# Two layers of graph message passing, one core: layer 1's destination one-hots from rows stored in tile order, and the identity product of four tiles as one matmul

## Chip, cores and metric

The kernel runs on 1 core of one Trainium2 chip. The metric is device time in microseconds, from the first to the last instruction of an execution.

## The reference

There are 6250 nodes with 128 features, and 106250 edges, sorted by destination, with 128 features each. Both layers gather node rows by `src` and sum messages by `dst`.

```python
# layer 0
msg = concat([x[src], edge_attr]) @ W_msg.T + b_msg
h   = segment_sum(msg, dst) / max(deg, 1)
x   = layernorm(x + relu(concat([x, h]) @ W_app.T + b_app))
# layer 1
h   = relu(concat([x[src], x[dst]]) @ W1 + b1)
w   = sigmoid(h @ W2 + b2)[:, 0]
att = x + segment_sum(w[:, None] * x[src], dst)
x   = layernorm(x + (layernorm(att) * gamma + beta))
```

## The kernel before, in words

Edges are cut into G = 104 groups of 1024, and a group into 8 tiles of 128: edge 8p + j of a group lies on partition p in tile j. Because the edges are sorted, the destinations of a group fall into a window of 128 nodes that begins at `base[g]`. The prologue works out these bases and checks that every group fits its window; all engines then branch on the result (the fallback for groups that do not fit, `general`, is not taken with these inputs).

Prologue. `dst_nat` holds a group's 1024 destinations on one partition (104 partitions). L266 subtracts the base and writes `rel_nat` in bf16, which SyncE stores in DRAM as `rel_rows` (L230), a row of 1024 per group, in the order of the edges.

Layer 0. For each group GpSimd issues 8 indirect DMAs (`gather_x`, L204) that bring `x[src]`, 512 bytes a row, into a ring of 4 slots. DVE builds the one-hots S of the destinations (L652), TensorE sums `x[src]` and the edge features by destination (L688) into PSUM, and DVE adds the windows up (L558). For each pair of blocks of 121 nodes the dense part runs in between, and stores two tables: `table`, with a node's new x and its product P with the upper half of W1, 1024 bytes a row; and `q_parts`, the product Q with the lower half of W1, in three bf16 parts.

Layer 1. For each group g, in slot u = g mod 4:
- SyncE loads the source indices, then broadcasts the group's row of `rel_rows` to 128 partitions (`rel_bc`, L771), then loads the window of `q_parts` (`q_win`, L756).
- GpSimd waits for the indices and for agg1 of group g - 4 (which frees the slot), and issues 8 indirect DMAs (L798) that gather 128 rows of `table` each into `ring`: x in the even 128 columns, P in the odd ones.
- DVE (`one_hots`, L827) builds ST, the one-hots with the window's node on the partition and the edge along the free axis: `rel_bc` is compared with the partition's number. Since `rel_bc` is in the order of the edges (8p + j) and ST is used tile by tile (j, then p), it is written through a view that steps by 128 elements. In DVE's order, this stands one group ahead of the rest.
- TensorE (`pre_activation`) waits for the gathers, `q_win` and ST, and computes P[src] + Q[dst] for each tile in a quarter of a PSUM bank: the identity times P (L891, f32), then ST times the three parts of Q (L893, bf16).
- DVE takes relu and the dot product with W2 (L569), ScalarE the sigmoid (L575), DVE weights the one-hots S (L856), and TensorE (`summed`, L904) sums the weighted x[src] by destination, one group later, which raises agg1. DVE adds the window to `acc_x` (L558).
- Every fourth group TensorE turns a finished block (L513), and DVE normalises it (L521 to L352).

The order on each engine is written out by hand: three turns of four groups unrolled, then a loop over turns. The lines that matter here are the one-hot of L827 and the order of `pre_activation`:

```python
nc.vector.tensor_scalar(ST[:, u, :, :].rearrange("w j p -> w p j"),
                        rel_bc[:, u, :].rearrange("w (p j) -> w p j", j=TILES),
                        iota_p[:, 0:1], None, ALU.is_equal).then_inc(st_ready, 1)
```

Of the kernel before, what the change touches and what calls it, by code (L numbers as in the profile page):

```python
# [26 lines left out]
ALU = mybir.AluOpType  # L27
# [3 lines left out]
E, N, D = 106250, 6250, 128  # L31
P = 128
TILES = 8
GE = P * TILES
# [44 lines left out]
def build(nc, x, src, dst, edge, w_msg, b_msg, w_app, b_app, w1, b1, w2, b2, gamma, beta, out):  # L79
# [11 lines left out]
    with ctx:  # L91
# [119 lines left out]
        with pro as block:  # L211
# [34 lines left out]
            def _(dve):  # L246
# [16 lines left out]
                dve.wait_ge(dve_pro, 2)  # L263
                nc.vector.tensor_scalar(base[:, :], low[:, :], float(BASE_MAX), None, ALU.min).then_inc(dve_pro, 1)
                dve.wait_ge(dve_pro, 3)
                nc.vector.tensor_scalar(rel_nat[:, :], dst_f[:, :], base[:, 0:1], None, ALU.subtract).then_inc(dve_pro, 1)  # L266
                nc.vector.tensor_scalar(base_l[:, :], ones[0:G, :], base[:, 0:1], None, ALU.mult)
                nc.vector.tensor_tensor(spread[:, :], high[:, :], base[:, :], ALU.subtract)
                nc.vector.tensor_tensor(fits[:, 1:2], low[:, :], floor[:, :], ALU.is_ge).then_inc(dve_pro, 1)
# [308 lines left out]
        def windowed():  # L578
# [234 lines left out]
            def dve_layer1(dve):  # L813
# [8 lines left out]
                def one_hots(i, u):  # L822
                    g = SLOTS * i + u
                    dve.wait_ge(row_in[u], DMA * (i + 1))
                    if there(i - 1):
                        dve.wait_ge(h_done, 2 * (g - SLOTS + 1))
                    nc.vector.tensor_scalar(ST[:, u, :, :].rearrange("w j p -> w p j"),  # L827
                                            rel_bc[:, u, :].rearrange("w (p j) -> w p j", j=TILES),
                                            iota_p[:, 0:1], None, ALU.is_equal).then_inc(st_ready, 1)

                def step(i, u):
# [48 lines left out]
            def pe_layer1(pe):  # L880
                def pre_activation(i, u):

                    g = SLOTS * i + u
                    pe.wait_ge(gath1[u], TILES * DMA * (i + 1))
                    pe.wait_ge(q_in[u], DMA * (i + 1))
                    pe.wait_ge(st_ready, g + 1)
                    if there(g - 2):
                        pe.wait_ge(dot_done, g - 1)
                    for j in range(TILES):
                        cols = ps4[2 * (u % 2) + j // 4][:, (j % 4) * D:(j % 4 + 1) * D]  # L890
                        nc.tensor.matmul(cols, ident[:, :], ring[:, u, (2 * j + 1) * D:(2 * j + 2) * D], start=True, stop=False)  # L891
                        for k in range(3):
                            last = nc.tensor.matmul(cols, ST[:, u, j, :], q_win[:, u, k * D:(k + 1) * D],  # L893
                                                    start=False, stop=k == 2)
                        if j % 4 == 3:
                            last.then_inc(h_done, 1)

                def summed(i, u):
                    g = SLOTS * i + u
# [338 lines left out]
```

## Time and profile before

| | |
|---|---|
| median of 3 runs | 2362.16 us (2362.8, 2352.63, 2362.16) |
| profiled execution, span | 2362.9 us |
| busy: GpSimd | 1780.2 us (75%) |
| busy: TensorE matmul | 1595.6 us (68%) |
| busy: DVE | 1550.6 us (66%) |
| busy: ScalarE | 119.4 us (5%) |
| mean granted TensorE clock | 0.787 of full |
| moved by DMA | 279.26 MB, 118 GB/s |

The span is that of one profiled execution, the runs are timed by themselves; the two agree to 0.1 us with the slowest run. The busy shares are averages over two layers: layer 0 lasts to about 1067 us, layer 1's gathers run from 1094.8 to 2327.2 us, and the last 36 us finish the last groups and blocks. A busy share says how much an engine works, not whether others wait for it; that is in the waits.

### The profile page before, as it was taken

The numbers are of one execution on the slowest core, as the hardware profiler recorded it, in microseconds if no ns is written. First come the engines' busy times: TensorE is split into PE (matmuls) and PEld (weight loads), VectorE is DVE, ScalarE is ACT, GpSimd is POOL, SyncE is SP. The second block draws the span as 40 slices with busy tenths as digits, with TensorE's granted clock in tenths as the row PEclk, the third lists the DMA queues.
The fourth block names the chain that finished last, engine by engine and source line by source line (L and its number), as shares of the span: only waits on it lengthen the run. The fifth ranks groups of instructions, "written<-read, shape, count | busy, mean of one in ns | idle before, by whom it ended". The sixth has DMA issues, their size and how long they took to land.

```text
span 2362.9 us, 38679 instructions
## 1 busy us (share of the span) xinstructions
PE 1595.6 (68%) x10412; PEld 1417.3 (60%) x10412; DVE 1550.6 (66%) x5926; ACT 119.4 (5%) x320; POOL 1780.2 (75%) x1672
## 2 busy tenths in 40 slices
PE   4777877776787778674666666666666666666664
PEld 3666666665566667563565656565655656665654
DVE  6566575666656665645577776777677767777776
ACT  2000000000000000000000000000000000000000
POOL 7777777777777777773777787778777777777773
PEclk9777698778877877876787777777777777777786
DMA  4334343434444333423444444444444444444441
GB/s 120 118 117 125 107 132 109 125 116 123 118 118 122 118 115 115 125 87 90 119 130 125 121 120 128 124 126 124 126 126 122 125 124 125 121 124 125 122 123 49
DMA packets 190044, 279.26 MB, mean 118 GB/s; under 512 B 78062, under 2 KB 123269, under 8 KB 190006
## 3 DMA queue, kind: packets, MB, share of 16 engines
q0 software_dynamic: 66560, 163.68, 24.4%
q1 hardware_dynamic: 103752, 100.66, 14.5%
q10 hardware_dynamic: 19693, 14.48, 2.3%
q8 instruction: 15, 0.25, 0.0%
q14 instruction: 24, 0.19, 0.0%
HBM read 263.98 MB, written 14.69 MB: 118 GB/s over the span
## 4 chain that ended last, share of the span: by engine, by line
POOL 53%; issue 19%; PE 16%; DMA 8%; DVE 1%; POOLq 0%; ACT 0%; DVEq 0%
POOL ring L204 27%; POOL ring L798 26%; PE ps L891 6%; DMA ring<-table,src_slot 5%; PE ps_agg L688 4%; PE ps L893 3%; DMA ring<-in_x_dram,src_slot 3%; PE ps_agg L904 1%; PE ps L467 0%; PE ps L469 0%; DVE S L856 0%; POOLq L314 0%; PE ps L468 0%; DMA q_parts<-q_blk 0%; DVE stats L322 0%
## 5 line engine op out<-in xcount | busy, mean ns | idle before, releaser
L798 POOL DMA_INDIRECT ring<-table,src_slot x832 | 979.0, 1177 | 286.8 <-issue 251.2
L204 POOL DMA_INDIRECT ring<-in_x_dram,src_slot x832 | 800.3, 962 | 259.3 <-issue 253.2
L891 PE MATMUL ps<-ring,ident 128*128 128x128 f32 x1664 | 524.7, 410 | 419.5 <-DMA ring<-table,src_slot 419.5
L688 PE MATMUL ps_agg<-S,ring 128*128 128x128 f32 x3328 | 526.6, 328 | 241.0 <-DMA ring<-in_x_dram,src_slot 234.3
L688 PEld LDWEIGHTS ps_agg<-S,ring 128*128 128x128 f32 x3328 | 495.5, 238 | 279.0 <-DMA ring<-in_x_dram,src_slot 253.4
L891 PEld LDWEIGHTS ps<-ring,ident 128*128 128x128 f32 x1664 | 378.6, 280 | 437.2 <-issue 394.0
L893 PE MATMUL ps<-q_win,ST 128*128 128x128 bf16 x2496 | 370.0, 274 | 0.0
L569 DVE SCALAR_TENSOR_TENSOR act_out<-ps,bcast 128x128 f32<-128x128 f32 x832 | 198.9, 298 | 229.1 <-PE ps L893 228.6
L893 PEld LDWEIGHTS ps<-q_win,ST 128*128 128x128 bf16 x2496 | 288.2, 130 | 35.3
L827 DVE TENSOR_SCALAR ST<-rel_bc,iota_p 128x1024 bf16<-128x1024 bf16 x104 | 260.6, 2509 | 0.1
L856 DVE TENSOR_SCALAR S<-iota_w,rel,weight 128x128 f32<-128x128 f32 x832 | 224.0, 357 | 5.6 <-ACT weight L575 3.8
L558 DVE TENSOR_TENSOR acc_x<-acc_x,ps_agg 128x128 f32 x208 | 59.7, 287 | 252.9 <-PE ps_agg L688 128.6
L904 PE MATMUL ps_agg<-S,ring 128*128 128x128 f32 x1664 | 210.1, 280 | 5.5 <-DVE S L856 5.5
L656 DVE TENSOR_REDUCE S_sum<-S 128x128 f32<-128x1024 f32 x104 | 197.7, 1901 | 3.6
L904 PEld LDWEIGHTS ps_agg<-S,ring 128*128 128x128 f32 x1664 | 195.6, 193 | 5.7 <-DVE S L856 5.7
L652 DVE TENSOR_SCALAR S<-iota_w,rel 128x128 f32<-128x128 f32 x832 | 177.6, 300 | 10.1 <-issue 0.2
L425 DVE TENSOR_SCALAR deg_max<-ps 121x2 f32<-121x2 f32 x26 | 4.1, 159 | 135.7 <-PE ps L417 135.7
L575 ACT ACTIVATE weight<-logit,b_col 128x8 f32<-128x8 f32 x104 | 31.3, 301 | 1150.9 <-DVE act_out L569 1150.9
L569 DVE DVE_READ_ACCUMULATOR act_out<-ps,bcast 128x1 f32 x832 | 69.3, 83 | 0.0
L479 DVE CAST q_blk<-ps 121x256 bf16<-121x256 f32 x26 | 10.9, 420 | 81.2 <-PE ps L469 81.2
L346 DVE SCALAR_TENSOR_TENSOR root<-newton,root 121x2 f32<-121x2 f32 x234 | 38.4, 164 | 8.1
L344 DVE TENSOR_TENSOR newton<-newton,root 121x2 f32<-121x2 f32 x234 | 38.2, 163 | 8.1
(112 smaller groups left out, 1038.7 us busy)
## 6 DMA issues: line engine op xcount, KB each, us to landing
ring<-in_edge_attr_dram SPq DMA_DIRECT2D x103, 512.0 KB, 3.4
rel_bc<-rel_rows SPq DMA_DIRECT2D x104, 256.0 KB, 3.4
ring<-in_x_dram,src_slot POOLq DMA_INDIRECT x832
ring<-table,src_slot POOLq DMA_INDIRECT x832
q_win<-q_parts SPq DMA_DIRECT2D x104, 96.0 KB, 2.1
table<-tab_blk ACTq DMA_DIRECT2D x26, 242.0 KB
q_parts<-q_blk ACTq DMA_DIRECT2D x26, 181.5 KB
src_slot<-in_src_dram SPq DMA_DIRECT2D x206, 4.0 KB, 1.5
```

Source lines behind the costliest of these rows:

```text
L204: nc.gpsimd.indirect_dma_start(out=ring[:, u, j * D:(j + 1) * D], out_offset=None, in_=x, in_offset=bass.IndirectOffsetOnAxis(ap=src_slot[ ...
L558: return nc.vector.tensor_tensor(into[:, bass.ds(at, W)], into[:, bass.ds(at, W)], psum_cols, ALU.add)
L569: last = nc.vector.scalar_tensor_tensor(act_out[:, j, :], cols, 0.0, w2_bc, ALU.max, ALU.mult, accum_out=logit[:, u, j:j + 1])
L652: last = nc.vector.tensor_scalar(S[:, u, j, :], iota_w[:, :], rel[:, bass.ds(TILES * g + j, 1)], None, ALU.is_equal)
L656: nc.vector.tensor_reduce(S_sum[:, u, :], S[:, u, :, :].rearrange("p j w -> p w j"), AX_X, ALU.add).then_inc(sum_ready, 1)
L688: last = nc.tensor.matmul(ps_agg[u % 2][:, at:at + W], ring[:, u, lhs_at + j * D:lhs_at + (j + 1) * D], S[:, u, j, :], start=j == 0, stop= ...
L798: nc.gpsimd.indirect_dma_start(out=ring[:, u, 2 * j * D:2 * (j + 1) * D], out_offset=None, in_=table, in_offset=bass.IndirectOffsetOnAxis( ...
L827: nc.vector.tensor_scalar(ST[:, u, :, :].rearrange("w j p -> w p j"), rel_bc[:, u, :].rearrange("w (p j) -> w p j", j=TILES), iota_p[:, 0: ...
L856: last = nc.vector.tensor_scalar(S[:, u, j, :], iota_w[:, :], rel[:, bass.ds(TILES * g + j, 1)], weight[:, u, j:j + 1], ALU.is_equal, ALU. ...
L891: nc.tensor.matmul(cols, ident[:, :], ring[:, u, (2 * j + 1) * D:(2 * j + 2) * D], start=True, stop=False)
L893: last = nc.tensor.matmul(cols, ST[:, u, j, :], q_win[:, u, k * D:(k + 1) * D], start=False, stop=k == 2)
L904: last = nc.tensor.matmul(ps_agg[u % 2][:, 0:W], ring[:, u, 2 * j * D:(2 * j + 1) * D], S[:, u, j, :], start=j == 0, stop=j == TILES - 1)
```

## The change

Two parts, both for layer 1. First, the rows of `rel_rows` are stored in the order in which ST is used: the prologue's subtraction reads the destinations in their order and writes `rel_nat` through a view that steps by 128 elements, once for all groups, and L827 then reads and writes contiguously. Second, the identity product of the four tiles of a PSUM bank is one matmul of 512 columns, whose moving operand is P of the four tiles (four runs of 128 columns, 256 apart); the twelve products with ST and Q follow, and add to the quarters.

```diff
-                nc.vector.tensor_scalar(rel_nat[:, :], dst_f[:, :], base[:, 0:1], None, ALU.subtract).then_inc(dve_pro, 1)
+                nc.vector.tensor_scalar(rel_nat[:, :].rearrange("g (j p) -> g p j", p=P),
+                                        dst_f[:, :].rearrange("g (p j) -> g p j", j=TILES),
+                                        base[:, 0:1], None, ALU.subtract).then_inc(dve_pro, 1)
...
-                    nc.vector.tensor_scalar(ST[:, u, :, :].rearrange("w j p -> w p j"),
-                                            rel_bc[:, u, :].rearrange("w (p j) -> w p j", j=TILES),
+                    nc.vector.tensor_scalar(ST[:, u, :, :].rearrange("w j p -> w (j p)"), rel_bc[:, u, :],
                                             iota_p[:, 0:1], None, ALU.is_equal).then_inc(st_ready, 1)
...
-                    for j in range(TILES):
-                        cols = ps4[2 * (u % 2) + j // 4][:, (j % 4) * D:(j % 4 + 1) * D]
-                        nc.tensor.matmul(cols, ident[:, :], ring[:, u, (2 * j + 1) * D:(2 * j + 2) * D], start=True, stop=False)
-                        for k in range(3):
-                            last = nc.tensor.matmul(cols, ST[:, u, j, :], q_win[:, u, k * D:(k + 1) * D],
-                                                    start=False, stop=k == 2)
-                        if j % 4 == 3:
-                            last.then_inc(h_done, 1)
+                    for half in range(2):
+                        bank_of = ps4[2 * (u % 2) + half]
+                        p_part = ring[:, u, half * GE:(half + 1) * GE].rearrange("p (j c) -> p j c", c=2 * D)[:, :, D:2 * D]
+                        nc.tensor.matmul(bank_of[:, :].rearrange("p (j c) -> p j c", c=D), ident[:, :], p_part,
+                                         start=True, stop=False)
+                        for j in range(4):
+                            for k in range(3):
+                                last = nc.tensor.matmul(bank_of[:, j * D:(j + 1) * D], ST[:, u, 4 * half + j, :],
+                                                        q_win[:, u, k * D:(k + 1) * D], start=False,
+                                                        stop=j == 3 and k == 2)
+                        last.then_inc(h_done, 1)
```

On TensorE, the first half of a group in layer 1 before (slot 0; `ps_0` is the first bank, L893 the products of ST and Q):

```order
L891 MATMUL ps_0<-ring,ident 128x128
L893 MATMUL ps_0<-q_win,ST 128x128 x3
L891 MATMUL ps_0<-ring,ident 128x128
L893 MATMUL ps_0<-q_win,ST 128x128 x3
L891 MATMUL ps_0<-ring,ident 128x128
L893 MATMUL ps_0<-q_win,ST 128x128 x3
L891 MATMUL ps_0<-ring,ident 128x128
L893 MATMUL ps_0<-q_win,ST 128x128 x3
L891 MATMUL ps_1<-ring,ident 128x128
```

and the whole group with the sum that follows it, of the change:

```order
L893 MATMUL ps_0<-ring,ident 128x512
L897 MATMUL ps_0<-q_win,ST 128x128 x12
L893 MATMUL ps_1<-ring,ident 128x512
L897 MATMUL ps_1<-q_win,ST 128x128 x12
L908 MATMUL ps_agg<-S,ring 128x128 x8
```

The identity products of a bank have moved ahead of all its ST products and are one instruction; the bank is handed on after its last ST product, as before.

On DVE, at the first groups of layer 1, before (ST is one-hots, L569 the dot product, L856 the weighting):

```order
L827 TENSOR_SCALAR ST<-rel_bc,iota_p 128x128x8
L862 MEMSET acc_x 128x6400
L827 TENSOR_SCALAR ST<-rel_bc,iota_p 128x128x8 x2
L569 SCALAR_TENSOR_TENSOR act_out,logit<-ps_0,bcast 128x128 x4
L569 SCALAR_TENSOR_TENSOR act_out,logit<-ps_1,bcast 128x128 x4
L856 TENSOR_SCALAR S<-iota_w,rel,weight 128x128 x8
```

and of the change:

```order
L829 TENSOR_SCALAR ST<-rel_bc,iota_p 128x1024
L863 MEMSET acc_x 128x6400
L829 TENSOR_SCALAR ST<-rel_bc,iota_p 128x1024 x2
L571 SCALAR_TENSOR_TENSOR act_out,logit<-ps_0,bcast 128x128 x4
L571 SCALAR_TENSOR_TENSOR act_out,logit<-ps_1,bcast 128x128 x4
L857 TENSOR_SCALAR S<-iota_w,rel,weight 128x128 x8
```

Nothing has moved on DVE; the one-hot's pattern is one run of 1024 instead of 128 rows of 8 with steps. In the prologue, the subtraction has gone the other way, from one run to 128 x 8.

## Rows read from the trace of the kernel before

**Rows 1.** Page: the chain of waits that ended last, shares of the span.
```profile
POOL 53%; issue 19%; PE 16%; DMA 8%; DVE 1%; POOLq 0%; ACT 0%; DVEq 0%
POOL ring L204 27%; POOL ring L798 26%; PE ps L891 6%; DMA ring<-table,src_slot 5%; PE ps_agg L688 4%; PE ps L893 3%; DMA ring<-in_x_dram,src_slot 3%; PE ps_agg L904 1%; PE ps L467 0%; PE ps L469 0%; DVE S L856 0%; POOLq L314 0%; PE ps L468
```

**Rows 2.** Groups by line, whole run: busy us, mean ns, then idle us before and its releaser.
```profile
L798 POOL DMA_INDIRECT ring<-table,src_slot x832 | 979.0, 1177 | 286.8 <-issue 251.2
L204 POOL DMA_INDIRECT ring<-in_x_dram,src_slot x832 | 800.3, 962 | 259.3 <-issue 253.2
L891 PE MATMUL ps<-ring,ident 128*128 128x128 f32 x1664 | 524.7, 410 | 419.5 <-DMA ring<-table,src_slot 419.5
...
L827 DVE TENSOR_SCALAR ST<-rel_bc,iota_p 128x1024 bf16<-128x1024 bf16 x104 | 260.6, 2509 | 0.1
...
L656 DVE TENSOR_REDUCE S_sum<-S 128x128 f32<-128x1024 f32 x104 | 197.7, 1901 | 3.6
```

**Rows 3.** Tile ring: durations of the gathers, ns min/median/max.
```profile
L204 POOL DMA_INDIRECT ring<-in_x_dram,src_slot x832: 943/947/7198, 2.6 to 1060.4; - x167
L798 POOL DMA_INDIRECT ring<-table,src_slot x832: 945/949/4584, 1094.8 to 2326.1; - x167
```

**Rows 4.** Timeline inside layer 1, all engines: start us, us, engine, line.
```profile
1806.94 2.87 POOL L798 DMA_INDIRECT ring<-table,src_slot  x1 [0.30 <-issue]
1807.19 2.50 DVE L827 TENSOR_SCALAR ST<-rel_bc,iota_p 128x1024 bf16<-128x1024 bf16 x1
...
1807.37 0.77 PE L891 MATMUL ps<-ring,ident 128*128 128x128 f32 x2 [3.38 <-DMA ring<-table,src_slot]
...
1809.10 0.74 PE L891 MATMUL ps<-ring,ident 128*128 128x128 f32 x2
...
1809.95 0.74 PE L891 MATMUL ps<-ring,ident 128*128 128x128 f32 x2
...
1812.45 0.44 PE L891 MATMUL ps<-ring,ident 128*128 128x128 f32 x2
...
1812.89 0.44 PE L891 MATMUL ps<-ring,ident 128*128 128x128 f32 x2
```

**Rows 5.** Timeline at 2079 us: the one-hot starts 0.59 us into a gather.
```profile
2079.40 3.21 POOL L798 DMA_INDIRECT ring<-table,src_slot  x1 [0.31 <-issue]
2079.99 2.50 DVE L827 TENSOR_SCALAR ST<-rel_bc,iota_p 128x1024 bf16<-128x1024 bf16 x1
```

**Rows 6.** Timeline at 2203 us: the one-hot starts 0.63 us into a gather.
```profile
2203.43 0.95 POOL L798 DMA_INDIRECT ring<-table,src_slot  x1 [0.30 <-issue]
...
2204.06 2.59 DVE L827 TENSOR_SCALAR ST<-rel_bc,iota_p 128x1024 bf16<-128x1024 bf16 x1
...
2204.68 2.30 POOL L798 DMA_INDIRECT ring<-table,src_slot  x1 [0.30 <-issue]
```

**Rows 7.** Who waited for whom, gather stretch of layer 1: us in total, times, longest.
```profile
PE ps L891 <- DMA ring<-table,src_slot: 419.1, 102, 20.3
```

**Rows 8.** Busy time of each engine in that stretch; last: granted clock, DMA share, GB/s.
```profile
1094.80:2327.20 1232.40, 792.61 (x5800) 735.45 (x5800) 875.00 (x3677) 41.70 (x128) 978.95 (x832) 0.78 0.44 123
```

**Rows 9.** DVE groups by form: contiguous operations near in size.
```profile
L261 DVE TENSOR_REDUCE low<-dst_f 104x1 f32<-104x1024 f32 x1 | 1.2, 1220 | 0.0
...
L266 DVE TENSOR_SCALAR rel_nat<-dst_f,base 104x1024 bf16<-104x1024 f32 x1 | 0.8, 753 | 0.0
...
L275 DVE CAST identb<-ident 128x128 bf16<-128x128 f32 x1 | 0.2, 231 | 0.0
```

**Rows 10.** Timeline of the start of the kernel.
```profile
26.13 0.75 DVE L266 TENSOR_SCALAR rel_nat<-dst_f,base 104x1024 bf16<-104x1024 f32 x1
...
26.46 1.24 POOL L204 DMA_INDIRECT ring<-in_x_dram,src_slot  x1 [0.30 <-issue]
...
34.23 1.02 POOL L204 DMA_INDIRECT ring<-in_x_dram,src_slot  x1 [5.28 <-issue]
```

**Rows 11.** Timeline of TensorE after the last gather.
```profile
2340.12 3.78 PE L904 MATMUL ps_agg<-S,ring 128*128 128x128 f32 x16 [5.48 <-DVE S L856]
```

## The prediction

> **What bounds the kernel now.** I read four views in this order. First the chain of waits [rows 1]: GpSimd's gathers hold 53% of the span, and most of "issue" (19%) is the pause between them. The layer 1 line L798 alone has 26%. Second the groups by line [rows 2]: L798 is 832 gathers, 979.0 us busy, with 251.2 us of pauses that wait for nothing shown. TensorE's first matmul of a group, L891, is idle 419.5 us before it, and always for a gather to land [rows 7]. So in layer 1 TensorE waits for GpSimd and not the other way round. Third, the durations of the gathers [rows 3]: the median is 0.949 us, the mean 1.177 [rows 2], the longest 4.584. A few are long. Fourth, the timeline, which says which ones: a gather that has the one-hot of L827 beside it. At 1806.94 a gather takes 2.87 us. It ends at 1809.81, and L827 ends at 1809.69, 0.12 us earlier [rows 4]. At 2079.40 it is the same: 3.21 us, ended 0.11 us after L827 [rows 5]. At 2203.43 L827 starts 0.63 us into a gather, which keeps its 0.95 us. L827 itself takes 2.59 us instead of 2.50, and it is the next gather, begun under L827, that is stretched to 2.30 us and ends 0.33 us after it [rows 6]. The reader should see a lock: from about 0.6 us into a gather, GpSimd needs something that L827 holds for its whole 2.5 us.
>
> How much is it in all? 979.0 us less 832 x 0.949 us is 189.4 us of stretching. Layer 0 has short DVE operations but no L827: 800.3 less 832 x 0.947 is 12.4 us, of which the very first gather (7.198 us) is 6.3, so short operations stretch 832 gathers by some 6 us [rows 2, 3]. I put the same 6 us in layer 1 to them, and **183.4 us to the 104 operations of L827**, 1.76 us each.
>
> The stretch from the first layer 1 gather to the last is 1232.4 us [rows 8], 11.85 us for each of 104 groups. Eight undisturbed gathers with their pauses are 8 x (0.949 + 251.2 / 832) = 10.0 us.
>
> **The change part by part.** *The one-hot in layer 1.* Same engine, place and count (104), same elements. Only the write pattern changes, from steps of 128 elements to contiguous. That the trace has a price for steps shows in the reductions: L656 reads with steps, 1.90 us; L261 reads as many elements in a row, 1.22 us [rows 2, 9]. The new operation is in no row. Its nearest is L266, a tensor_scalar of 1024 contiguous elements into bf16, but from f32: 0.753 us, the upper end. The lower end is 0.231 us, a cast of 128 elements, mostly fixed cost [rows 9]. The input is now half as wide as L266's and the fixed cost stays, so I take 0.5 us, the middle. DVE is then 2.0 us per group less busy, worth nothing by itself: DVE is busy 875.0 of 1232.4 us and the chain gives it 1% [rows 1, 8].
>
> The worth is on GpSimd. An operation of length L that starts s into a gather (s below 0.6) ends it at s + L + 0.12, so it stretches it by s + L - 0.83 if that is above zero. With L = 0.5 that is at most 0.27 us, and spread over the 1.25 us from gather to gather 0.27 x 0.27 / 2 / 1.25 = 0.03 us per group: 3 us left of 183.4. With 0.231 us it is 0; with 0.753 us at most 0.52 and on average 0.11, 11 us. If the operation went at one element per cycle as L261 does (1.22 us), 0.33 us on average for the gather under way and some 0.13 for the next one leave 48 us. A gain beyond the 189.4 us has no place in the rows.
>
> The Trainium skill (VectorE: DVE Perf Modes, the perf-mode tier table) has a contiguous bf16 tensor_scalar between SBUF tiles at four elements per cycle, 693 ns for 2048; an estimate from it for 1024 is 693 - 267 = 426 ns, and the sum would end 1 to 2 us lower than mine.
>
> A rule that speaks against the change: the Trainium skill (SBUF — State Buffer, Who interferes with whom) says that exactly the fast two-port modes of DVE lock GpSimd out for the whole instruction. By that rule the trace agrees (0.12 us after L827's end), the new operation still locks, and only its length shrinks, which is what the 3 us above stand for.
>
> *The identity product.* Per group, 8 matmuls of 128 columns become 2 of 512, with the same columns and 6 fewer identity loads; the 24 one-hot products stay. In the part where TensorE runs at the lower of its levels, a tile takes 0.85 us from start to start, and 0.44 us in the later part [rows 4]. What goes is at most what is not columns, so between 0 and some 1 us per group. It lies in TensorE's wait for the gather (419.1 / 102 = 4.1 us per group [rows 7]) and is worth nothing in the steady stretch. It counts once, after the last gather: -0.5 us. If the cover were gone (TensorE's group longer than the gathers' 10.0 us) it would pay.
>
> *The row table.* L266 now writes with steps of 128 elements: between 0.753 us as now [rows 9] and 2.50 us as L827 [rows 4], which has this very write pattern and which I take: +1.75 us. The store of the rows, and the check that all engines branch on, come behind it. GpSimd has finished its early gathers and waits 5.28 us for that branch [rows 10], so it is on the path. The gather at 26.46 us is stretched (1.24 us now), in the shade of that wait.
>
> *What is late next.* GpSimd's slot wait (agg1 of four groups back) stays early: a group's last matmul comes about two groups after its gathers end, and the slot is wanted after three. SyncE's loads run three groups ahead. The DMA share goes from 0.44 [rows 8] to 0.44 x 11.85 / 10.1 = 0.52.
>
> Sum: 2362.9 - 183.4 + 3.0 + 1.75 - 0.5 = **2184 us**. The profiled span of 2362.9 lies 0.7 us above the runs' median of 2362.16, so nothing is corrected.
>
> **The rivals.**
> A. *GpSimd stays the pacer, the lock shrinks* (above), 2184 us. Its own range: down to 2168 (the runs of before already differ by 10 us, and the other 6 us of stretching may go), up to 2235 (the operation at one element per cycle).
> B. *TensorE becomes the pacer on the way.* At its lower level a group takes 8 x 0.85 + 3.78 = 10.6 us [rows 4, 11], with the turned block every fourth group 10.8, more than the 10.05 us of the gathers. If it stayed there: 2184 + 0.75 x 104 = 2262 us. Against it: the granted clock is 0.78 [rows 8], the tiles go over to 0.44 us within each group [rows 4], and busy time is 792.6 / 104 = 7.6 us per group.
> C. *Slower: the 512 columns come from four runs of 128 with gaps, and TensorE reads them more slowly.* At half speed L891's 524.7 / 104 = 5.0 us per group [rows 2] double: 7.6 + 5.0 = 12.7 us, over the 11.85 us of now by 0.8: 2362.9 + 83 = 2446 us. It decides from 11.85 - 7.6 = 4.2 us more per group, that is L891 84% slower. Against it: each run is contiguous, as before.
> D. *The one-hot isn't faster*, because steps were not its cost (1024 elements in 2.5 us is slow beyond what L656 lost by steps). Then only the row table remains: 2364 to 2365 us.
>
> **How the numbers follow.** A 0.82, B 0.10, C 0.03, D 0.05. What can be told from no change for this kernel is about 0.5%, 12 us. Faster by more: A and B, 0.92. Within: D, 0.05. Slower: C, 0.03. The range 2168 to 2240 holds nearly all of A and leaves out B, C and D, under 2 in 10.
>
> **What would show it.** The one-hot (now L829) at about 0.5 us, x104; the layer 1 gathers with a median of 0.95 and a mean near 0.96 us, busy sum about 800; the stretch from the first to the last gather about 1050 us instead of 1232.4; TensorE's wait before the identity matmul down from 4.1 to some 2 us per group; the first gather behind the branch 1.7 us later. Wrong: GpSimd's idle time with a releaser TensorE (B or C), gathers of 2 to 3 us left (D), or a mean gather over 1.0 us (the operation holds the lock for longer than taken).

## The result, and the profile after

| | before | changed |
|---|---|---|
| median of 4 runs, taken in turn | 2357.86 us (2352.63 to 2362.8) | 2177.74 us (2176.2 to 2179.84) |
| ratio, 95% interval | | 0.923 (0.921 to 0.9251) |
| span of the profiled execution | 2362.9 us | 2176.5 us |
| mean granted TensorE clock | 0.787 | 0.816 |

The change makes the kernel 7.7% faster: 180.1 us in the medians, 186.4 us between the profiled spans. The page of the changed kernel, the chain of waits and then the groups by line, against [rows 1, 2]:

```profile
POOL 47%; PE 20%; issue 18%; DMA 11%; DVE 2%; POOLq 0%; SPq 0%; ACT 0%; DVEq 0%
...
L800 POOL DMA_INDIRECT ring<-table,src_slot x832 | 793.8, 954 | 285.5 <-issue 242.5
L204 POOL DMA_INDIRECT ring<-in_x_dram,src_slot x832 | 801.7, 964 | 258.2 <-issue 252.8
...
L893 PE MATMUL ps<-ring,ident 128*128 128x512 f32 x416 | 325.6, 875 | 332.5 <-DMA ring<-table,src_slot 329.3
...
L829 DVE TENSOR_SCALAR ST<-rel_bc,iota_p 128x1024 bf16<-128x1024 bf16 x104 | 50.3, 484 | 0.1
```

The one-hot takes 0.484 us instead of 2.509. The 832 gathers of layer 1 take 793.8 us instead of 979.0, 185.2 us less, which is all but 1.2 us of what the span lost. Layer 0's gathers, which the change does not touch, stand at 801.7 against 800.3. The durations of the gathers, against [rows 3]:

```profile
L204 POOL DMA_INDIRECT ring<-in_x_dram,src_slot x832: 940/944/6952, 2.9 to 1060.6; - x167
L800 POOL DMA_INDIRECT ring<-table,src_slot x832: 941/946/1124, 1094.0 to 2140.0; - x167
```

The median is 3 ns lower, which the change did not make (see **before_again**), and the longest layer 1 gather fell from 4.584 to 1.124 us. The stretch of those gathers, busy time of PE, PEld, DVE, ACT and POOL, then clock, DMA share and GB/s, against [rows 8]:

```profile
1094.00:2141.00 1047.00, 694.26 (x4564) 487.16 (x4564) 672.24 (x3680) 41.91 (x129) 793.76 (x832) 0.83 0.53 145
```

From the first gather's start to the last one's end it is 1046.9 us, before 1232.3: 185.4 of the 186.4 us are here. Who waited for whom in it, against [rows 7]:

```profile
PE ps L893 <- DMA ring<-table,src_slot: 329.3, 103, 16.6
...
POOL ring L800 <- issue: 242.5, 796, 0.3
POOL ring L800 <- DMA q_parts<-q_blk: 32.4, 1, 32.4
POOL ring L800 <- PE ps_agg L908: 10.7, 35, 0.3
```

Behind its first gather of the layer, which waits 32.4 us for the end of layer 0's tables (33.5 before), GpSimd still waits for nobody: the 10.7 us with TensorE as releaser are 35 of the ordinary pauses of 0.3 us, and with those of "issue" they add up to 253.2 us, as before (251.2 + 2.1). TensorE still waits for a gather in 103 of the 104 groups. The timeline at the same place as [rows 4], then at a place where the one-hot starts half a microsecond into a gather, as in [rows 5], and then one where a gather begins under the one-hot, as in [rows 6]. A 512-column product in f32 stands in the trace as two instructions, as the 128-column one did in [rows 4], so `x2` is one product:

```profile
1809.01 0.95 POOL L800 DMA_INDIRECT ring<-table,src_slot  x1 [0.30 <-issue]
1809.02 0.48 DVE L829 TENSOR_SCALAR ST<-rel_bc,iota_p 128x1024 bf16<-128x1024 bf16 x1
1810.26 0.95 POOL L800 DMA_INDIRECT ring<-table,src_slot  x1 [0.30 <-issue]
...
1810.75 2.05 PE L893 MATMUL ps<-ring,ident 128*128 128x512 f32 x2 [4.75 <-DMA ring<-table,src_slot]
...
1813.73 1.08 PE L893 MATMUL ps<-ring,ident 128*128 128x512 f32 x2
```

```profile
1722.03 1.10 POOL L800 DMA_INDIRECT ring<-table,src_slot  x1 [0.30 <-issue]
...
1722.53 0.48 DVE L829 TENSOR_SCALAR ST<-rel_bc,iota_p 128x1024 bf16<-128x1024 bf16 x1
```

```profile
1729.42 0.47 DVE L829 TENSOR_SCALAR ST<-rel_bc,iota_p 128x1024 bf16<-128x1024 bf16 x1
1729.69 1.02 POOL L800 DMA_INDIRECT ring<-table,src_slot  x1 [0.30 <-issue]
```

Begun 0.01 us into a gather, the one-hot is over before the point near 0.6 us at which the prediction has the gather need what it holds, and the gather keeps its 0.95 us. Begun 0.50 us in, it ends at 1723.01 and the gather at 1723.13: the 0.12 us of [rows 4], now at a cost of 0.15 us instead of some 2. The gather at 1729.69, begun 0.27 us into the one-hot, ends 0.82 us after it, not 0.33 as in [rows 6], at a cost of 0.07 us. 25 gathers of this trace are of that kind.

### The profile page after: what moved, and what is told of

Read it like the earlier page. It is cut to its first block, busy times and chain, and to the rows that moved or that the text cites. A ratio compares the mean times of both kernels' runs of the same rounds, so it can differ in the third digit from the quotient of the medians.

```text
span 2176.5 us, 36183 instructions
## 1 busy us (share of the span) xinstructions
PE 1490.2 (68%) x9164; PEld 1162.7 (53%) x9164; DVE 1348.2 (62%) x5926; ACT 119.4 (5%) x320; POOL 1596.4 (73%) x1672
## 4 chain that ended last, share of the span: by engine, by line
POOL 47%; PE 20%; issue 18%; DMA 11%; DVE 2%; POOLq 0%; SPq 0%; ACT 0%; DVEq 0%
POOL ring L204 30%; POOL ring L800 16%; PE ps L893 8%; DMA ring<-table,src_slot 8%; PE ps L897 5%; PE ps_agg L908 3%; PE ps_agg L690 3%; DMA ring<-in_x_dram,src_slot 2%; DMA x_blk<-in_x_dram 1%; DVE S L857 0%; SPq L601 0%; DVE stats L324 0%; POOLq L317 0%; DMA q_parts<-q_blk 0%; POOLq L316 0%
## 5 line engine op out<-in xcount | busy, mean ns | idle before, releaser
L800 POOL DMA_INDIRECT ring<-table,src_slot x832 | 793.8, 954 | 285.5 <-issue 242.5
L204 POOL DMA_INDIRECT ring<-in_x_dram,src_slot x832 | 801.7, 964 | 258.2 <-issue 252.8
L893 PE MATMUL ps<-ring,ident 128*128 128x512 f32 x416 | 325.6, 875 | 332.5 <-DMA ring<-table,src_slot 329.3
L571 DVE SCALAR_TENSOR_TENSOR act_out<-ps,bcast 128x128 f32<-128x128 f32 x832 | 190.2, 287 | 250.3 <-PE ps L897 249.6
L897 PEld LDWEIGHTS ps<-q_win,ST 128*128 128x128 bf16 x2496 | 213.7, 121 | 186.2 <-issue 186.2
L893 PEld LDWEIGHTS ps<-ring,ident 128*128 128x128 f32 x416 | 87.0, 259 | 350.3 <-issue 269.5
L897 PE MATMUL ps<-q_win,ST 128*128 128x128 bf16 x2496 | 231.3, 259 | 0.0
L829 DVE TENSOR_SCALAR ST<-rel_bc,iota_p 128x1024 bf16<-128x1024 bf16 x104 | 50.3, 484 | 0.1
```

The source lines that it names most:

```text
L204: nc.gpsimd.indirect_dma_start(out=ring[:, u, j * D:(j + 1) * D], out_offset=None, in_=x, in_offset=bass.IndirectOffsetOnAxis(ap=src_slot[ ...
L571: last = nc.vector.scalar_tensor_tensor(act_out[:, j, :], cols, 0.0, w2_bc, ALU.max, ALU.mult, accum_out=logit[:, u, j:j + 1])
L800: nc.gpsimd.indirect_dma_start(out=ring[:, u, 2 * j * D:2 * (j + 1) * D], out_offset=None, in_=table, in_offset=bass.IndirectOffsetOnAxis( ...
L893: nc.tensor.matmul(bank_of[:, :].rearrange("p (j c) -> p j c", c=D), ident[:, :], p_part, start=True, stop=False)
L897: last = nc.tensor.matmul(bank_of[:, j * D:(j + 1) * D], ST[:, u, 4 * half + j, :], q_win[:, u, k * D:(k + 1) * D], start=False, stop=j == ...
```

## The experiments

"Excess" below is the busy sum of the 832 layer 1 gathers less 832 times their median: 189.4 us before, 6.7 us in the changed kernel. Times are medians, with the ratio to the kernel before on the same chip and its 95% interval.

### Each part alone

**onehot_only** is the changed kernel with the identity product of each tile as a matmul of its own, as before:

```diff
-                    for half in range(2):
-                        bank_of = ps4[2 * (u % 2) + half]
...
+                    for j in range(TILES):
+                        cols = ps4[2 * (u % 2) + j // 4][:, (j % 4) * D:(j % 4 + 1) * D]
+                        nc.tensor.matmul(cols, ident[:, :], ring[:, u, (2 * j + 1) * D:(2 * j + 2) * D], start=True, stop=False)
...
```

> The changed row table and the contiguous one-hot, with the identity products as before (8 of 128 columns). Theory (GpSimd's stretched gathers were all of the gain, TensorE lies in its wait): within 2 us of the changed kernel's 2177.7 us, so 2177 to 2181; gathers' mean 0.95 us; TensorE's wait for the gathers shorter than in the changed kernel by some 0.5 us per group. Rival (the 512-column product carries part of the gain): 2190 us or more.

2182.66 us (2180.85 to 2186.51), ratio 0.9253 (0.9234 to 0.9273); gathers 797.2 us, stretch 1050.4. The one-hot alone gives nearly all of the gain. The time is 1.7 us above what my theory allowed. TensorE waits less for the gathers, as expected: 266.5 us, 2.6 us per group, against 3.2 in the changed kernel.

**pe_only** is the kernel before with the same edit the other way round: only the 512-column product.

> The identity product of four tiles as one matmul of 512 columns, with the one-hot and the row table as before. Theory: 2355 to 2362 us as before; gathers' mean 1.18 us; TensorE's wait for the gathers longer by some 0.5 us per group. Rival (TensorE's part counts): 2345 us or less.

2354.55 us (2352.13 to 2357.5), ratio 0.9974 (0.9964 to 0.9983); gathers 973.6 us. TensorE waits more: 459.2 us for gathers in 104 groups, 4.4 us each, against 4.1 [rows 7]. So the product of one piece is hidden behind the gathers, as predicted, yet the median is 6.0 us lower and 0.5 us under the range that I had expected, a small gain and not none. I come back to these 6 us below.

### What makes a DVE operation hold the gathers

My first theory, from the rule in the prediction: only the fast two-port forms of DVE hold GpSimd. **stepped_stt** has the stepped one-hot of before as an operation with a second full SBUF operand (`ones_b`, bf16 ones), which I took for a form without that mode:

```diff
-                    nc.vector.tensor_scalar(ST[:, u, :, :].rearrange("w j p -> w p j"),
-                                            rel_bc[:, u, :].rearrange("w (p j) -> w p j", j=TILES),
-                                            iota_p[:, 0:1], None, ALU.is_equal).then_inc(st_ready, 1)
+                    nc.vector.scalar_tensor_tensor(ST[:, u, :, :].rearrange("w j p -> w p j"),
+                                                   rel_bc[:, u, :].rearrange("w (p j) -> w p j", j=TILES),
+                                                   iota_p[:, 0:1], ones_b[:, :].rearrange("w (p j) -> w p j", j=TILES),
+                                                   ALU.is_equal, ALU.mult).then_inc(st_ready, 1)
```

> The kernel before, with the one-hot still written in steps of 128 elements but as a scalar_tensor_tensor (compare, then times a bf16 tile of ones), which takes one element at a time and has two inputs. Lock theory (what counts is that the tensor_scalar in its two-port mode holds GpSimd out, not how long DVE is at it): no gather of 2 to 3 us is left although the operation is at least as long as before (2.5 us); mean gather 0.95; 2178 to 2182 us if it takes under 4 us, up to 2290 us if it takes 5 us, since DVE is then the fuller engine (5.9 us of other work per group and 5). Rival (any long DVE operation beside a gather, or its stepped writes, slow GpSimd): gathers of 3 us and 2355 us or more.

2516.64 us, ratio 1.0667 (1.0645 to 1.0689). The theory fell. Its groups, and its timeline:

```profile
L800 POOL DMA_INDIRECT ring<-table,src_slot x832 | 1129.9, 1358 | 286.8 <-issue 249.8 <-DMA q_parts<-q_blk 33.7 <-PE ps_agg L907 3.3
...
L829 DVE SCALAR_TENSOR_TENSOR ST<-rel_bc,iota_p,ones_b 128x1024 bf16<-128x1024 bf16 x104 | 495.7, 4770 | 87.5 <-issue 58.6 <-PE ps L896 28.9
```

```profile
1819.36 0.95 POOL L800 DMA_INDIRECT ring<-table,src_slot  x1 [0.30 <-issue]
...
1819.65 4.77 DVE L829 SCALAR_TENSOR_TENSOR ST<-rel_bc,iota_p,ones_b 128x1024 bf16<-128x1024 bf16 x1
...
1820.62 4.11 POOL L800 DMA_INDIRECT ring<-table,src_slot  x1 [0.30 <-issue]
```

The gather under way when the operation starts (0.29 us in) keeps its 0.95 us, where [rows 4] had one stretched at 0.25 us in. But the next one, begun under the operation, takes 4.11 us and ends at 1824.73, 0.31 us after it. Over the whole trace, of 57 gathers under way when an operation starts only two are stretched (one had begun 0.07 us before it, the other under the operation before), 25 begun in its first 0.1 us keep their time, and all 103 begun later under it are stretched. So an operation with two SBUF inputs holds GpSimd too, but it catches a gather near its start, where the tensor_scalar of the kernel before catches one up to 0.6 us under way.

**stepped_psum** takes the second SBUF input away: the partition's number stands once per partition in a PSUM bank (`ps_node`) and is broadcast.

```diff
+        ps_node = bank("ps_node")
...
+                nc.vector.tensor_copy(ps_node[:, 0:1], iota_pi[:, :])
...
-                    nc.vector.tensor_scalar(ST[:, u, :, :].rearrange("w j p -> w p j"),
-                                            rel_bc[:, u, :].rearrange("w (p j) -> w p j", j=TILES),
-                                            iota_p[:, 0:1], None, ALU.is_equal).then_inc(st_ready, 1)
+                    nc.vector.tensor_tensor(ST[:, u, :, :].rearrange("w j p -> w p j"),
+                                            rel_bc[:, u, :].rearrange("w (p j) -> w p j", j=TILES),
+                                            ps_node[:, 0:1].to_broadcast([P, GE]).rearrange("w (p j) -> w p j", j=TILES),
+                                            ALU.is_equal).then_inc(st_ready, 1)
```

> The kernel before, one-hot in steps of 128 elements, as a tensor_tensor with its second input in PSUM: one SBUF input, stepped writes, 4 to 5 us. Theory (blocking by ports): gathers undisturbed, mean 0.95; DVE is then the fuller engine if it takes 5 us (10.9 us per group): 2180 to 2290 us. Rival (stepped writes block): gathers of 3 to 5 us and 2500 us, as the stepped scalar_tensor_tensor gave.

2369.06 us, ratio 1.0044 (1.0031 to 1.0057). Its timeline, and its waits in layer 1:

```profile
1810.07 4.71 DVE L829 TENSOR_TENSOR ST<-rel_bc,ps_node 128x1024 bf16<-128x1024 bf16 x1 [3.87 <-issue]
...
1810.73 0.94 POOL L800 DMA_INDIRECT ring<-table,src_slot  x1 [1.99 <-PE ps_agg L907]
```

```profile
PE ps_agg L907 <- DVE S L859: 344.1, 70, 6.4
POOL ring L800 <- issue: 293.2, 768, 3.6
...
POOL ring L800 <- PE ps_agg L907: 141.8, 63, 3.6
```

An operation of 4.7 us beside it, and the gather takes 0.94 us. The excess is 2.1 us, less than in the changed kernel. The blocking is gone and nothing is gained, because the pacer has changed: the operation adds 4705 - 2509 = 2196 ns to DVE per group, TensorE now waits for DVE's weighted one-hots, and GpSimd for TensorE (141.8 us) to free the slot. The gathers are 189.8 us shorter than in the kernel before (789.2 against 979.0), and GpSimd is idle 183.1 us longer before them (469.9 against 286.8). Part of that stands under "issue", whose longest pause is now 3.6 us, so the trace does not name TensorE for all of it. What follows the last gather is 12.7 us longer (48.4 against 35.8), which makes the whole slightly slower. My 2290 us had missed this chain. It is also a warning: a whole lock removed, and nothing gained.

**contiguous_stt** and **contiguous_psum** are the same two edits to the contiguous one-hot of the changed kernel:

```diff
-                    nc.vector.tensor_scalar(ST[:, u, :, :].rearrange("w j p -> w (j p)"), rel_bc[:, u, :],
-                                            iota_p[:, 0:1], None, ALU.is_equal).then_inc(st_ready, 1)
+                    nc.vector.scalar_tensor_tensor(ST[:, u, :, :].rearrange("w j p -> w (j p)"), rel_bc[:, u, :],
+                                                   iota_p[:, 0:1], ones_b[:, :], ALU.is_equal, ALU.mult).then_inc(st_ready, 1)
```

and, for **contiguous_psum**, in its place:

```diff
+                    nc.vector.tensor_tensor(ST[:, u, :, :].rearrange("w j p -> w (j p)"), rel_bc[:, u, :],
+                                            ps_node[:, 0:1].to_broadcast([P, GE]), ALU.is_equal).then_inc(st_ready, 1)
```

> The changed kernel with its contiguous one-hot as a scalar_tensor_tensor with two SBUF inputs (about 1.2 us, one element at a time). After the stepped one, which stretched only gathers that began under it, the theory is now: an operation with two SBUF inputs takes what a gather needs at its start, and the gather ends 0.31 us after it; a gather already under way keeps its 0.95 us. So at 1.2 us: a gather begun in the first 0.6 us of the operation ends 0.1 to 0.6 us late, mean excess 0.1 to 0.2 us per group, mean gather 0.97; 2185 to 2200 us. Rival (stepped writes alone did the blocking): no gather over 1.0 us, 2173 to 2178 us. Rival (the first theory, no blocking without the two-port mode): also 2173 to 2178 us.

2210.59 us (2205.64 to 2218.84), ratio 0.9374 (0.9347 to 0.9401); excess 37.2 us. The direction was right, the size was not. In its timeline:

```profile
1812.68 1.28 DVE L831 SCALAR_TENSOR_TENSOR ST<-rel_bc,iota_p,ones_b 128x1024 bf16<-128x1024 bf16 x1
1812.97 1.81 POOL L802 DMA_INDIRECT ring<-table,src_slot  x1 [0.30 <-issue]
```

The gather begun under the operation ends at 1814.78, 0.82 us after it (1813.96) instead of the 0.31 that I had reckoned with. 0.82 us is the same for the gathers begun 0.1 to 1.1 us into the operation, however long each was held. Why it is 0.31 behind a long one, no run shows.

> The changed kernel with its contiguous one-hot as a tensor_tensor whose second input, the partition's number, lies in PSUM: one SBUF input, no two-port mode, some 1.2 to 1.4 us. Theory (the second SBUF input or the two-port mode is what blocks): no gather is stretched by it, the 92 gathers over 0.96 us of the changed kernel lose those beside the one-hot; 2172 to 2177 us, at or just under the changed kernel though the operation is longer. Rival (any long DVE write to SBUF holds up the gather): mean excess 0.3 to 0.5 us per group, 2205 to 2230 us.

2174.16 us (2171.09 to 2176.81), ratio 0.9204 (0.9182 to 0.9225); excess 3.2 us. A one-hot 2.5 times as long as the changed kernel's (1216 against 484 ns) gives at least as short a time, since it holds nobody. The gathers that run beside it have 0.6 us of excess in all; beside the changed kernel's one-hot they have 4.5. So what counts here of an operation in a holding form is its length; of one in the other form, only DVE's own time.

### Can the length be cut in another way?

**split4** is the kernel before with the stepped one-hot as four operations of 256 elements:

```diff
+                    for c in range(4):
+                        last = nc.vector.tensor_scalar(ST[:, u, :, 32 * c:32 * (c + 1)].rearrange("w j p -> w p j"),
+                                                       rel_bc[:, u, 256 * c:256 * (c + 1)].rearrange("w (p j) -> w p j", j=TILES),
+                                                       iota_p[:, 0:1], None, ALU.is_equal)
+                    last.then_inc(st_ready, 1)
```

> The kernel before, with the stepped one-hot of 1024 elements as four of 256 elements, one after the other (about 0.7 us each, in sum no less than 2.5 us). Lock theory with the lock held per instruction: a gather that waits gets in when the one under way ends, so a group is stretched by one short operation at most twice (0 to 0.5 us each) instead of 1.76 us: 2190 to 2250 us. Rival (the total of the time in such operations counts, back to back they hold as one): 2355 us or more.

2355.91 us, ratio 0.9988 (0.997 to 1.0005), no difference, far from what I expected. The timeline says why:

```profile
1808.60 2.93 POOL L798 DMA_INDIRECT ring<-table,src_slot  x1 [0.31 <-issue]
...
1808.91 2.51 DVE L828 TENSOR_SCALAR ST<-rel_bc,iota_p 128x256 bf16<-128x256 bf16 x4
```

The four take 2.51 us together and hold GpSimd as one; the gather ends 0.11 us after the last. Four pieces back to back leave no gap for a gather that is under way. One that begins under them gets a little further than under one long operation: begun some 0.27 us after their start, it ends 0.12 us after the last piece, in the kernel before 0.31. The sum is the same, 981.6 us of gathers against 979.0. Pieces with other DVE work between them were not tried.

**stepped_read** is the kernel before with the steps on the other side: ST written contiguously, `rel_bc` read in steps of 8 elements (16 bytes).

```diff
-                    nc.vector.tensor_scalar(ST[:, u, :, :].rearrange("w j p -> w p j"),
-                                            rel_bc[:, u, :].rearrange("w (p j) -> w p j", j=TILES),
+                    nc.vector.tensor_scalar(ST[:, u, :, :],
+                                            rel_bc[:, u, :].rearrange("w (p j) -> w j p", j=TILES),
```

> The kernel before, with the one-hot written contiguously and rel_bc read in steps of 8 elements (16 bytes), the row table untouched. Theory (the write's steps of 256 bytes are the cost and a read in steps costs less, as the reductions of layer 0 with steps take 1.90 us against 1.22 without): the operation takes 0.6 to 1.5 us, 2185 to 2240 us. Rival (any step takes the operation to 2.5 us): 2355 us or more.

2235.09 us, ratio 0.9465 (0.9444 to 0.9485), as expected. The operation takes 1.133 us, excess 66.5 us. This one-line edit, which needs no other order of the stored rows, has 70% of the gain (5.35 of 7.7%). It also prices the steps: 0.484 us contiguous, 1.133 with reads in steps of 16 bytes, 2.509 with writes in steps of 256 bytes, for the same 1024 elements.

### The row table, and both kernels once more

**after_again** and **before_again** are the two kernels once more, on one chip with the two experiments that follow.

> The changed kernel once more, beside the kernel before on the same chip: 2175 to 2183 us, ratio 0.921 to 0.926. A median gather of 0.946 us as in the kernels run since, and, if the kernel before has 0.946 us too on this chip and not 0.949 us, the 3 ns per gather (1664 gathers, 5 us) between the first two traces were the chip's and not the change's.

2178.11 us (2174.82 to 2180.06) against 2357.2, ratio 0.9238 (0.9221 to 0.9256): the result again.

> The kernel before, on the same chip as the others: gathers of layer 1 in sum 976 to 979 us, 3 to 5 us above the kernel with the 512-column product alone (973.6), by the gathers beside the one-hot (one-hots start at other phases of a gather). Theory on that kernel's 6 us: most of it is this. Rival: the gathers' sum is the same and the 6 us lie between the layers or behind the last gather.

A single run, 2353.78 us, span 2352.1. The gathers of L798 take 973.9 us, 5.1 us less than in the first trace of the same kernel and the same as in **pe_only** (973.6). I had expected 976 to 979 there, so the gathers beside the one-hot don't explain what **pe_only** is lower. Their median is 0.946 us here and 0.949 in the first trace, and layer 0's likewise 0.944 against 0.947 [rows 3]; all traces but the first have the lower two. Over 1664 gathers, 3 ns each are 5 us that no edit made. The two traces of the same kernel lie 10.8 us apart in span: 4.3 before layer 1's first gather, 5.2 from there to the end of its last one, 1.2 behind it.

**table_contiguous** is the changed kernel with the prologue's subtraction contiguous as before. The stored rows are then in the order of the edges while ST is used by tiles, so this kernel leaves the order of the rows out and its one-hots belong to other edges; every operation, size and wait is the same.

```diff
-                nc.vector.tensor_scalar(rel_nat[:, :].rearrange("g (j p) -> g p j", p=P),
-                                        dst_f[:, :].rearrange("g (p j) -> g p j", j=TILES),
-                                        base[:, 0:1], None, ALU.subtract).then_inc(dve_pro, 1)
+                nc.vector.tensor_scalar(rel_nat[:, :], dst_f[:, :], base[:, 0:1], None, ALU.subtract).then_inc(dve_pro, 1)
```

> The changed kernel with the prologue's subtraction written contiguously again; layer 1's one-hots then belong to other edges (the order of the row table is left out). My prediction's term: the branch and the first gather behind it come 1.75 us earlier than in the changed kernel. Rival (the store of the rows waits behind the loads of the edges in the DMA queues, so an earlier store lands no earlier): 0.7 us or less, with the time from the end of the subtraction to the first operation of layer 0 longer by 1 us or more than the changed kernel's 5.0 us.

A single run, 2177.79 us, span 2176.1. The start of the kernel in the timeline, of **table_contiguous** and then of **after_again**:

```profile
26.36 0.75 DVE L266 TENSOR_SCALAR rel_nat<-dst_f,base 104x1024 bf16<-104x1024 f32 x1
...
34.46 1.01 POOL L204 DMA_INDIRECT ring<-in_x_dram,src_slot  x1 [5.28 <-issue]
```

```profile
27.25 2.50 DVE L266 TENSOR_SCALAR rel_nat<-dst_f,base 104x1024 bf16<-104x1024 f32 x1
27.61 2.45 POOL L204 DMA_INDIRECT ring<-in_x_dram,src_slot  x1 [0.30 <-issue]
...
34.56 1.02 POOL L204 DMA_INDIRECT ring<-in_x_dram,src_slot  x1 [4.51 <-issue]
```

The subtraction ends 2.64 us later (29.75 against 27.11), and the first gather behind the branch starts 0.10 us later. The DMA share (last but one column) of the stretches from 29 to 32 us shows what the slack is made of, again **table_contiguous** first:

```profile
29.00:30.00 1.00, 0.28 (x3) 0.09 (x2) 0.49 (x3) 0.71 (x4) 0.17 (x1) 1.00 0.47 136
30.00:31.00 1.00, 0.00 (x0) 0.00 (x0) 0.00 (x0) 0.00 (x0) 0.00 (x0) 1.00 0.14 43
31.00:32.00 1.00, 0.00 (x0) 0.00 (x0) 0.00 (x0) 0.00 (x0) 0.00 (x0) 1.00 0.05 18
```

```profile
29.00:30.00 1.00, 0.29 (x3) 0.20 (x1) 0.95 (x5) 0.68 (x2) 1.00 (x1) 1.00 0.07 29
30.00:31.00 1.00, 0.75 (x4) 0.57 (x4) 0.30 (x3) 0.53 (x3) 0.05 (x1) 1.00 0.35 82
31.00:32.00 1.00, 0.13 (x3) 0.02 (x2) 0.49 (x3) 0.00 (x0) 0.00 (x0) 1.00 0.63 223
```

In both, the DMA engines fall silent at about 32 us, and the restart comes some 2.5 us later. With the early subtraction the traffic before that runs on at a low share to the end; with the late one it pauses at 29 us and comes at once. I read this as one end that both kernels share, set by something other than the subtraction; that the store of the rows stands behind earlier loads is inferred, not shown. That the term is nothing does not hang on this pair: in the eight traces with the contiguous subtraction, the first gather behind the branch starts 7.07 to 8.10 us after the subtraction's start (7.66 on average), and in the six with the stepped one, 1.75 us longer in itself, 7.28 to 8.04 us after it (7.56).

### A version that beats both

**all_psum** is **contiguous_psum** with the one-hots S of both layers compared with a window index in PSUM too (layer 0's is shown; layer 1's has the same edit):

```diff
+                nc.vector.tensor_copy(ps_node[:, W:2 * W], iota_i[:, :])
...
-                        last = nc.vector.tensor_scalar(S[:, u, j, :], iota_w[:, :],
+                        last = nc.vector.tensor_scalar(S[:, u, j, :], ps_node[:, W:2 * W],
```

> The kernel with the contiguous one-hot against a PSUM operand, and also the one-hots S of both layers compared with a window index that lies in PSUM, so that none of them is in a two-port mode. Theory (short two-port operations stretch gathers by some 6 us in layer 0 and 4 us in layer 1): 8 to 10 us under that kernel's 2174 us, so 2163 to 2169 us, with DVE busier (a 128-element operation from PSUM takes some 0.30 to 0.36 us, as the dot products do) and still not the pacer. Rival (the short ones' stretching is something else, or DVE's longer steps cost in the stretches between and after the layers): 2174 us or more.

2168.9 us (2167.16 to 2169.94), ratio 0.9203 (0.9187 to 0.9219), on the same chip as the changed kernel's 2178.11 us (**after_again**): 9 us less, the best of all, and their ranges don't meet. Its groups on the page:

```profile
L803 POOL DMA_INDIRECT ring<-table,src_slot x832 | 788.8, 948 | 285.7 <-issue 242.5
L205 POOL DMA_INDIRECT ring<-in_x_dram,src_slot x832 | 795.3, 956 | 258.0 <-issue 253.0
```

Gathers take 6.1 us less in layer 1 and 4.6 in layer 0 than in **after_again** (794.9 and 799.9). The S operations are longer for it (302 to 343 ns in layer 0, 364 to 403 in layer 1), and DVE is busy 786 of 1043 us in the stretch. So about half of what the short operations cost layer 0 goes as well: its excess without the very first gather falls from 8.2 us in **after_again** to 3.8. This edit keeps the tensor_scalar and moves only its operand, so here the operand alone makes the difference; **stepped_psum** and **contiguous_psum** changed the form of the instruction with it.

## Why the prediction was right, point by point

The prediction was 2184 us in a range of 2168 to 2240, and faster; it came out at 2177.74 us, and by the mechanism of case A. Its steps:

- **GpSimd paces layer 1 and the one-hot holds it: right.** The first-to-last-gather stretch was to be about 1050 us and is 1046.9; the sum of the gathers about 800 us and is 793.8; their mean near 0.96 us and is 0.954. **stepped_psum** and **contiguous_psum** show the cause itself: the same comparison on DVE with one operand in PSUM, and no gather is held. That the sum came within 6.3 us of the median says nothing on its small terms, since the runs of the kernel before spread over 13 us (2352.63 to 2365.39).
- **183.4 us to the one-hot: right.** The gathers lost 185.2 us, of which 832 x 3 ns = 2.5 are the lower median. Those that overlap a one-hot had 186.9 us of excess and have 4.5.
- **The new operation at 0.5 us: right**, 0.484 us. The Trainium skill's estimate of 426 ns (VectorE: DVE Perf Modes, the perf-mode tier table) is 58 ns low.
- **3.0 us left over: a little small, and one part missing.** The gathers under way when the one-hot starts have 2.3 us of excess, which is the part that the formula covers. Those begun under it have 2.2 us, which for an operation of 0.5 us I had put at nothing. The short operations have the rest, 2 to 3 us, where I had taken 6. Together it is 6.7 us against 9. For a one-hot of 1.2 us I had said 48 us; **stepped_read** (1.133 us) has 66.5, 63.4 of them beside the one-hot, because a gather begun under a short operation ends up to 0.82 us after it, and the 0.33 us of [rows 6] came from a long one.
- **The row table at +1.75 us: wrong.** The operation is as long as taken (2.51 us), but "it is on the path" failed: **table_contiguous** puts it at 0.1 us, and over all traces it is nothing that can be seen. The 0.73 us by which the first gather behind the branch came later (34.96 against 34.23 [rows 10]) go with a subtraction that began 0.80 us later (26.93 against 26.13), because its input landed later in that execution. The idle 5.28 us of [rows 10] told who waits, but not for which of several things. The rows of before held a hint: between the end of L266 at 26.88 and the restart at 34.23 lie 7.35 us, far more than the few short operations behind it need.
- **The identity product at -0.5 us: undersized, and its cause is open.** **pe_only** is 6.0 us under the kernel before in the median, **onehot_only** 4.5 to 4.9 us over the changed kernel, so some 5 us stand where the sum had 0.5. It isn't less waiting of GpSimd for TensorE, which no trace shows. The traces hold only part of it. The stretch of layer 1's gathers is 1050.4 us in **onehot_only** and 1046.9 and 1048.1 in the two traces of the changed kernel, and 2.3 to 3.4 us of that are longer gathers: 10 of them had begun up to 0.08 us before the one-hot and took 1.32 to 1.37 us, against one in **after_again** and none in the first trace. Whether the product moves the one-hots to such places or chance does, three traces can't tell. In single traces the gathers of **pe_only** and **before_again** are alike (973.6 and 973.9 us), and their spans are 2354.1 and 2352.1. On one chip the kernel before runs between 2353 and 2363 us and **pe_only** between 2352 and 2358, without the upper part of that range. Why, the runs don't tell.
- **TensorE's wait from 4.1 to some 2 us per group: wrong in size.** It is 329.3 / 103 = 3.2 us. I had taken the 1.8 us by which a group is shorter off the wait and left out the other side: a group now costs TensorE less by the wider product and by a higher granted clock (0.83 in the stretch against 0.78). TensorE is busy 694.3 us there instead of 792.6, 0.95 us less per group.
- **The rivals.** B (TensorE paces) needed GpSimd idle behind TensorE beyond the pause of 0.3 us; there is none. In the timeline above, both levels of TensorE's clock are inside one group, as before: the group's first 512-column product takes 2.05 us, where the granted clock is 0.5 of full, and its second 1.08, while the clock rises to full (0.72 from 1813 to 1814 us, 1.00 after). C (columns in four runs with gaps) is shown wrong by the same rows: a 128-column product took 0.74 us at the lower level [rows 4], four of them 2.96 us, one of 512 takes 2.05. D (steps aren't the cost) is shown wrong by the 0.484 us.
- **Who holds whom: right in its consequence, incomplete in my reading.** I had read the lock as one of the fast two-port form alone. **stepped_stt** shows that the gathers of this kernel are also held by an operation with two SBUF inputs (4.11 us), **stepped_psum** that they are free beside one with a single SBUF input and the other in PSUM (0.94 us). The Trainium skill (SBUF — State Buffer, Who interferes with whom) says that an operation with two SBUF inputs contends with GpSimd instructions that read SBUF and not with those that only write it, and that one with at most one SBUF input and outside the two-port modes doesn't contend. Both runs agree with it: the gathers read their row numbers from `src_slot`, which lies in SBUF.

## What to carry to other kernels

Where GpSimd issues the gathers that pace a kernel, look at the longest of them in the timeline and at what DVE runs beside them: what a DVE operation costs is then its length while it holds GpSimd, whatever the busy shares say. Shorten it (contiguous on the written side first, then on the read side) or move its small operand to PSUM, so that at most one input comes from SBUF; cutting it into pieces back to back buys nothing. Before taking the longer, harmless form, count what it adds to DVE, since it may make DVE the pacer.

## What the runs showed of the hardware beyond what I expected

- A DVE operation with two SBUF inputs holds a gather begun more than 0.1 us after its start (4.77 us of operation, 4.11 us of gather), but not one that was 0.29 us under way; the contiguous tensor_scalar stretched one that was 0.50 us under way.
- After the holding operation ends, the gather ends 0.11 to 0.12 us later if it was under way, about 0.3 us later if begun under a long one (2.5 or 4.8 us), and 0.82 us later if begun under one of 0.48, 1.13 or 1.28 us.
- Four operations back to back hold a gather that is under way as one of 2.51 us does.
- As a tensor_tensor with one operand in PSUM, the comparison of 1024 elements goes from 0.484 to 1.216 us contiguous, and from 2.509 to 4.705 us with writes in steps of 256 bytes; the hold goes in both.
- A gather of 128 rows takes GpSimd 0.944 us for rows of 512 bytes and 0.946 us for rows of 1024 (0.947 and 0.949 in the first trace), and the pause after it is 0.30 us where nothing else is waited for: twice the bytes cost GpSimd 2 ns.
